# Shared batches read their transposed rows from DRAM, and the first attention steps run in another order

## What was changed

Five parts. (1) The turned rows that the router uses (h_turned) are stored to a DRAM tensor h_kept for each batch and loaded into hT, which has four buffers now, by SyncE's queue; ScalarE's norming, TensorE's transposes and ScalarE's copy of the shared branch are gone. The convolution goes to either of two PSUM banks by turns, in the item of its own number instead of the next one. (2) In the stretch after the loop the plan has another order: the routing weights of the first 14 batches come right behind step N, and the product with V of the last pair is taken out of step N+2 and put ahead of shared item 1. (3) At the start the context goes to ScalarE's queue, and the V half of Wkv too. (4) ScalarE makes the second half of the first turned rows; VectorE splits the V half of Wkv in step 0 behind the low part of Q, and does the first two parts of the layer norm of batch 1 behind the low part of K; wo is split in step 0 and 1 instead of 2. (5) TensorE runs 14 matmuls on the identity ahead of the first transposes and 4 behind them, whose results are not used.

```diff
         N = att.N
-        before = {0: [N], 1: [N + 1], 2: [N + 2, N + 3]}
         during = {2: [N + 4, N + 5], 3: [N + 6], 4: range(N + 7, N + 11), 5: [N + 11], 6: range(N + 12, N + 15),
                   7: range(N + 15, N + 19), 8: [N + 19]}
         reads = {3: [N + 6], 5: [N + 11], 6: [N + 14]}
-        items = []
-        for i in range(EARLY):
-            items += [("attend", n) for n in before.get(i, ())]
-            if i == 2:
-                items += [("reads", N + 3), ("weights", slice(0, WEIGHED))]
+        items = [("attend", N), ("weights", slice(0, WEIGHED)), ("shared", 0), ("gate", 0),
+                 ("attend", N + 1), ("soon", N + 2), ("shared", 1), ("late", N + 2), ("gate", 1),
+                 ("attend", N + 3), ("reads", N + 3)]
+        for i in range(2, EARLY):
             items.append(("shared", i))
...
+        def load_turned(b):
+            sp.wait_ge(att.h_out, 16 * (b + 1))
+            if b >= 4:
+                sp.wait_ge(gu_full, b - 3)
+            sp.dma_start(hT[:, b % 4, :, PAD:PAD + SQ], h_kept[b]).then_inc(hT_in[b % 4], 16)
+
+        def shared(i):
+            if 4 <= i + 3 < B:
+                load_turned(i + 3)
+
+        for b in range(4):
+            load_turned(b)
...
-        def rows(b):
-            if b >= 2:
-                act.wait_ge(t_full, b - 1)
-            act.wait_ge(shift_ready, 1 if QT * b < WEIGHED else 2)
-            for t in range(QT):
-                n = QT * b + t
-                last = nc.scalar.activation(h_row[:, b % 2, t, :], X[:, n, :], ACT.Identity,
-                                            bias=h_shift[:, n:n + 1], scale=kept.h_rstd[:, n:n + 1])
-            last.then_inc(h_ready, 1)
...
-                act.wait_ge(t_full, i + 1)
-                if i == 0:
-                    act.wait_ge(pads_set, 2)
-                if i >= 2:
-                    act.wait_ge(gu_full, i - 1)
-                nc.scalar.activation(hT[:, i % 2, :, PAD:PAD + SQ],
-                                     pts[:].rearrange("p (k t) -> p k t", k=KD), ACT.Copy).then_inc(hT_ready, 1)
...
+            if on[0]:
+                act.wait_ge(gu_full, i + 1)
+                if i >= 2:
+                    act.wait_ge(gated_ready, i - 1)
+                nc.scalar.activation(act_sh[:, i % 2, :], pgs[i % 2][:, 0:SQ], ACT.Silu).then_inc(silu_done, 1)
...
-                pe.wait_ge(h_ready, i + 1)
-                if i:
-                    pe.wait_ge(hT_ready, i)
-                for t in range(QT):
-                    for k in range(KD):
-                        last = nc.tensor.transpose(pts[:, k * SQ + t * P:k * SQ + (t + 1) * P],
-                                                   h_row[:, i % 2, t, k * P:(k + 1) * P], ident[:])
-                last.then_inc(t_full, 1)
-            if on[1]:
-                m = i - 1
-                pe.wait_ge(hT_ready, m + 1)
-                if m:
-                    pe.wait_ge(gated_ready, m)
+                pe.wait_ge(hT_in[i % 4], 16 * (i // 4 + 1))
+                if i == 0:
+                    pe.wait_ge(pads_set, 2)
+                if i >= 2:
+                    pe.wait_ge(gated_ready, i - 1)
                 taps = [(k, j) for k in range(KD) for j in range(KS_)]
                 for n, (k, j) in enumerate(taps):
-                    nc.tensor.matmul(pgs[:, 0:SQ], kept.w_cv[:, j, k, :], hT[:, m % 2, k, j:j + SQ],
+                    nc.tensor.matmul(pgs[i % 2][:, 0:SQ], kept.w_cv[:, j, k, :], hT[:, i % 4, k, j:j + SQ],
                                      start=(n == 0), stop=(n == len(taps) - 1))
                 for k in range(KD):
-                    last = nc.tensor.matmul(pgs[:, SQ:2 * SQ], kept.w_su[:, k, :], hT[:, m % 2, k, PAD:PAD + SQ],
-                                            start=(k == 0), stop=(k == KD - 1))
+                    last = nc.tensor.matmul(pgs[i % 2][:, SQ:2 * SQ], kept.w_su[:, k, :],
+                                            hT[:, i % 4, k, PAD:PAD + SQ], start=(k == 0), stop=(k == KD - 1))
                 last.then_inc(gu_full, 1)
...
+                if k == 0 and known(j):
+                    act.wait_ge(h_out, 16 * j)
                 nc.scalar.activation(h_turned[:, k, :], H_COLS, ACT.Copy).then_inc(h_read, 1)
...
-        sp.dma_start(ctx_t[0:SC, :], ctx_in[0]).then_inc(ctx_loaded, 16)
         rows = x.rearrange("b (q p) d -> p (b q) d", p=P)
         sp.dma_start(X[:, 0:QT, :], rows[:, 0:QT, :]).then_inc(x_in, 16)
         for i, v in enumerate((ln1_g, ln1_b, ln2_g, ln2_b)):
             sp.dma_start(gb[:, i, :], v.rearrange("(k p) -> p k", p=P),
                          allow_slow_non_contiguous=True).then_inc(ln_in, 16)
-        for i in range(KD, 3 * KD):
-            k, n = i % KD, i // KD - 1
-            sp.dma_start(w_stage[i], Wkv[k * P:(k + 1) * P, n * INNER:(n + 1) * INNER]).then_inc(w_in[i], 16)
+        for k in range(KD):
+            sp.dma_start(w_stage[KD + k], Wkv[k * P:(k + 1) * P, 0:INNER]).then_inc(w_in[KD + k], 16)
...
+            at = phase(bb, u, has, TURN + 2)
+            if at:
+                j, v = at
+                sp.wait_ge(h_read, KD * j + KD)
+                sp.dma_start(h_kept[bass.ds(j, 1)].rearrange("a p k t -> p (a k) t"), h_turned[:]).then_inc(h_out, 16)
...
-            if isinstance(bb, int) and bb == 0 and u == 2:
+            if isinstance(bb, int) and bb == 0 and u == 1:
...
+    def second_rows(act):
+        n, bank, free, _ = filled("L", KD, 0, 1)
+        act.wait_ge(tables, 1)
+        act.wait_ge(ln_in, 16 * 4)
+        act.wait_ge(pj_full, n + 1)
+        nc.scalar.activation(lT32[:, 1, 0:SQ], bank[:, 0:SQ], ACT.Identity, bias=gb[:, 3, 1:2], scale=gb[:, 2, 1:2])
+        nc.scalar.activation(lT32[:, 1, SQ:SKV], bank[:, SQ:SKV], ACT.Identity, bias=gb[:, 1, 1:2],
+                             scale=gb[:, 0, 1:2]).then_inc(free, 1)
+        act.wait_ge(free, 2)
+        nc.scalar.activation(lT[:, 0, 0, 1, :], lT32[:, 1, :], ACT.Copy).then_inc(row_hi, 1)
+
     def scalar(act):
+        act.dma_start(ctx_t[0:SC, :], ctx_in[0]).then_inc(ctx_loaded, 16)
...
+        for k in range(KD):
+            act.dma_start(w_stage[2 * KD + k], Wkv[k * P:(k + 1) * P, INNER:2 * INNER]).then_inc(w_in[2 * KD + k], 16)
...
+            if i == 2 * KD:
+                second_rows(act)
...
-            if isinstance(bb, int) and bb == 0 and u == 2:
-                for i in range(2):
-                    act.wait_ge(wo_in[i], 16)
-                    copy(wo[:, 0, wo_half(i), :], wo_stage(i), ACT.Copy).then_inc(wo_hi, 1)
+            if isinstance(bb, int) and bb == 0 and u == 0:
+                act.wait_ge(wo_in[0], 16)
+                copy(wo[:, 0, wo_half(0), :], wo_stage(0), ACT.Copy).then_inc(wo_hi, 1)
             if has(0):
                 n, bank, _, _ = filled("K", PAIRS, bb, u)
                 act.wait_ge(pj_full, n + 1)
                 copy(K_hl[:, r, 0, :], bank[:, 0:SKVE], ACT.Copy).then_inc(k_hi, 1)
+            if isinstance(bb, int) and bb == 0 and u == 0:
+                act.wait_ge(wo_in[1], 16)
+                copy(wo[:, 0, wo_half(1), :], wo_stage(1), ACT.Copy).then_inc(wo_hi, 1)
...
-        for k in range(KD):
-            transposed(0, 0, k)
-            split_rows(0, 0, k, 0)
-        split_weights(range(KD, 3 * KD))
+        transposed(0, 0, 0)
+        split_rows(0, 0, 0, 0)
+        split_weights(range(KD, KD + 1))
+        dve.wait_ge(row_hi, 1)
+        dve.sem_inc(ln_chain, 1)
+        tt(lT[:, 0, 1, 1, :], lT32[:, 1, :], lT[:, 0, 0, 1, :].bitcast(F32), ALU.subtract).then_inc(lt_ready, 1)
+        split_weights(range(KD + 1, 2 * KD))
         dve.wait_ge(gates, 1)
+
+        def low_outputs(bb, u):
+            m, v = PAIRS * bb + u - LAG_AV, (u - LAG_AV) % 2
+            dve.wait_ge(ot_hi, m + 1)
+            tt(OT_hl[:, v, 1, :], ov[:, 0:SQ], OT_hl[:, v, 0, :].bitcast(F32), ALU.subtract).then_inc(ot_lo, 1)
 
         def step(bb, u, has):
             b, p, r = bb + u // PAIRS, u % PAIRS, u % 2
+            if has(LAG_AV) and not has(LAG_T):
+                low_outputs(bb, u)
...
+            late_norm = isinstance(bb, int) and bb == 0 and u < 2
+            if exists(b + 1) and exists(b) and p < 3 and not late_norm:
                 layer_norm(b + 1, p)
...
-            if has(LAG_AV):
-                m, v = PAIRS * bb + u - LAG_AV, (u - LAG_AV) % 2
-                dve.wait_ge(ot_hi, m + 1)
-                tt(OT_hl[:, v, 1, :], ov[:, 0:SQ], OT_hl[:, v, 0, :].bitcast(F32), ALU.subtract
-                   ).then_inc(ot_lo, 1)
+            if isinstance(bb, int) and bb == 0 and u == 0:
+                split_weights(range(2 * KD, 3 * KD))
+            if has(LAG_AV) and has(LAG_T):
+                low_outputs(bb, u)
             if has(0):
                 _, bank, free, _ = filled("K", PAIRS, bb, u)
                 dve.wait_ge(k_hi, PAIRS * bb + u + 1)
                 tt(K_hl[:, r, 1, :], bank[:, 0:SKVE], K_hl[:, r, 0, :].bitcast(F32), ALU.subtract
                    ).then_inc(free, 1)
```

(124 more changed lines are left out.)

10 lines of the change are left out of this document (4 added, 6 removed).

## The computation

```python
x = x + tanh(g_xattn[0]) * attention(ctx_1024, layernorm(x), ...)
x = x + tanh(g_ffn[0]) * ffn(layernorm(x), ...)

def attention(image_embeds, latents, ...):           # 77 context rows, 256 own rows per batch
    x = layer_norm(image_embeds, ln1_g, ln1_b)
    l = layer_norm(latents, ln2_g, ln2_b)
    q = l @ Wq
    k, v = split(concatenate([x, l], axis=1) @ Wkv, 2, axis=-1)
    w = softmax(einsum('bhqd,bhkd->bhqk', q * scale, k * scale))
    return einsum('bhqk,bhkd->bhqd', w, v) @ Wo       # heads put side by side first

def ffn(hidden, ...):                                 # 15 experts, an identity expert, top 2 of 16
    probs = softmax(flat @ router_w + router_bias)
    top_w, top_i = top_k(probs, 2)                    # top_w normed to a sum of 1
    routed = combine[:, 15:16] * flat
    for e in range(15):
        routed += combine[:, e:e+1] * (silu(flat @ gate_w[e]) * (flat @ up_w[e]) @ down_w[e])
    gate = conv1d(hidden, conv_w, padding=(2, 0))
    shared = silu(gate) * (hidden @ sh_up) @ sh_down
    return shared + routed
```

## Where the time went without the edit

| what | value |
|---|---|
| time, median of 3 runs | 1304.1 us (1301.31 to 1305.29) |
| profiled execution | 1300.85 us, span 1299.1 us |
| busy: TensorE matmul (PE), weight load (PEld) | 1233.8 us (95%), 1014.8 us (78%) |
| busy: VectorE (DVE), ScalarE (ACT), GpSimd (POOL) | 880.0 us, 787.4 us, 460.1 us |
| chain of waits by engine | PE 89%, DVE 5%, issue 2%, ACT 2% |
| PE busy in 0 to 16, 16 to 30, 30 to 52 us | 0.00, 7.88, 17.87 us |
| PE busy in 52 to 1036 us | 970.74 of 984 us |
| PE busy in 1036 to 1064, 1064 to 1104 us | 22.33 of 28, 37.90 of 40 us |
| PE busy in 1104 to 1276, 1276 to 1299.1 us | 165.95 of 172, 11.08 of 23.1 us |

### Profiler output for the unedited kernel

How to read it: one execution, slowest core, us unless ns; L and a number is a source line. 1 busy time by engine, 2 the same in 40 slices (tenths; PEclk the granted TensorE clock), 3 DMA queues, 4 the chain that set the end, 5 groups by cost and what they waited for, 6 DMA issues and landing times.

```text
span 1299.1 us, 28231 instructions
## 1 busy us (share of the span) xinstructions
PE 1233.8 (95%) x8982; PEld 1014.8 (78%) x8982; DVE 880.0 (68%) x2646; ACT 787.4 (61%) x2278; POOL 460.1 (35%) x638
## 2 busy tenths in 40 slices
PE   3899999999999999999999999999999989999996
PEld 2788888888887888788878887888888868887774
DVE  5676677777777777777777777777776645444554
ACT  2766666666666666566656665666666666444442
POOL 2422323333333333333333333333423222444554
PEclk9999999999999999999999999999999999999998
DMA  8910000000000000000000000000000151445666
GB/s 253 314 51 2 3 2 3 18 4 17 4 18 5 17 12 10 10 14 12 10 10 13 12 10 14 10 12 10 9 10 14 44 160 45 120 130 169 195 207 211
DMA packets 61839, 70.90 MB, mean 55 GB/s; under 512 B 7072, under 2 KB 56176, under 8 KB 61680
## 3 DMA queue, kind: packets, MB, share of 16 engines
q1 hardware_dynamic: 54192, 48.91, 13.1%
q0 software_dynamic: 6912, 18.95, 4.1%
q10 hardware_dynamic: 576, 1.05, 0.2%
HBM read 35.19 MB, written 33.70 MB: 53 GB/s over the span
## 4 chain that ended last, share of the span: by engine, by line
PE 89%; DVE 5%; issue 2%; ACT 2%; DMA 1%; POOL 1%; DVEq 0%; SPq 0%; POOLq 0%; ACTq 0%
PE pj L1358 28%; PE ov L1423 14%; PE st L1388 11%; PE st L1404 11%; PE yb L1484 6%; PE st L560 5%; PE pj L513 3%; PE ov L579 3%; DVE PT L1342 2%; PE st L550 2%; PE pj L516 1%; PE ov L1013 1%; PE yb L527 1%; PE st L572 1%; ACT K_hl L1181 1%
## 5 line engine op out<-in xcount | busy, mean ns | idle before, releaser
L1161 ACT ACTIVATE probs<-st,neg_max 128x333 f32<-128x333 f32 x512 | 268.8, 538 | 266.8 <-DVE neg_max L1309 238.4
L1106 POOL TENSOR_TENSOR probs<-probs,inv_sum 128x333 f32<-128x333 f32 x128 | 94.7, 740 | 654.3 <-DVE inv_sum L1320 654.3
L1309 DVE TENSOR_REDUCE neg_max<-st 128x2 f32<-128x666 f32 x256 | 205.8, 845 | 130.4 <-PE st L1404 130.4
L1423 PE MATMUL ov<-PT,V 128*64 128x256 f32 (+1 forms) x1536 | 197.8, 393 | 0.0
L1388 PE MATMUL st<-ident,probs 128*128 128x128 f32 (+1 forms) x1536 | 189.0, 272 | 0.2 <-ACT probs L1161 0.2
L1388 PEld LDWEIGHTS st<-ident,probs 128*128 128x128 f32 (+1 forms) x1536 | 176.2, 143 | 3.4 <-issue 0.8
L1404 PE MATMUL st<-K_hl,Q_hl 64*128 64x334 f32 x1536 | 152.5, 330 | 15.5 <-issue 9.5
L1342 DVE COPY PT<-st 128x512 f32<-128x512 f32 x256 | 163.7, 681 | 0.0
L1358 PE MATMUL pj<-wkv,lT 128*128 128x512 f32 (+1 forms) x576 | 158.4, 410 | 3.9 <-DVE Q_hl L1324 3.8
L1423 PEld LDWEIGHTS ov<-PT,V 128*64 128x64 f32 (+1 forms) x1536 | 100.3, 138 | 64.6 <-issue 28.4
L1404 PEld LDWEIGHTS st<-K_hl,Q_hl 64*128 64x128 f32 x1536 | 117.7, 186 | 34.5 <-issue 19.7
(11 more groups left out here) (177 smaller groups left out, 1801.1 us busy)
## 6 DMA issues: line engine op xcount, KB each, us to landing
slots_x<-zeros SPq DMA_DIRECT2D x10, 1032.0 KB, 13.8
V<-slots_x SPq DMA_DIRECT2D x80, 129.0 KB
yg<-routed_y SPq DMA_DIRECT2D x32, 256.0 KB
out<-X SPq DMA_DIRECT2D x32, 128.0 KB
X<-in_x SPq DMA_DIRECT2D x2, 1024.0 KB, 13.9
w_gu<-in_L_ffn_expert_gate_w SPq DMA_DIRECT2D x2, 960.0 KB, 8.6
w_gu<-in_L_ffn_expert_up_w SPq DMA_DIRECT2D x2, 960.0 KB, 10.3
w_dn<-in_L_ffn_expert_down_w SPq DMA_DIRECT2D x1, 1920.0 KB, 13.7
```

Source lines behind the costliest of these rows:

```text
L1106: pool.tensor_tensor(probs[:, v, 0, 0:SKV], probs[:, v, 0, 0:SKV], inv_sum[:, v, 0:1].to_broadcast([P, SKV]), ALU.mult).then_inc(normed, 1)
L1161: nc.scalar.activation(probs[:, v, i, 0:SKV], st_bank(i)[:, 0:SKV], ACT.Exp, bias=neg_max[:, v, i:i + 1], accum_out=sums[:, v, i:i + 1]).t ...
L1309: nc.vector.tensor_reduce(neg_max[:, v, 2 * i:2 * i + 2], st[i][:, :, 0:SKV], AX.X, ALU.max, negate=True).then_inc(maxed, 1)
L1423: last = mm(ov[half * HALF:(half + 1) * HALF, 0:SQ], V[0:kn, kt, head * DH:(head + 1) * DH], PT[0:kn, v, kt, half * SQ:(half + 1) * SQ], s ...
```

## Measured

Faster: a run takes 1.6% less time than it did.

The kernel after took 1282.5 us (median of 4 runs, 1280.09 to 1283.23) against 1302.7 us before: ratio 0.9837, 95% interval 0.9817 to 0.9857, so 20 us less.

What follows compares the result with a forecast made beforehand. TensorE, 95% busy and holding 89% of the chain of waits, was taken to bound both places changed. 4 + 6 + 7 = 17 us less, 1 us kept for queue waits: 1304.1 - 16 = 1288 us, from 1279 to 1298.

Steps and rivals of the forecast that it cites:

- The start: Ahead of the third scores: about 1.9 us for wo copies and 2 us for half the splits, 4 us less.
- the dummy matmuls: At the start: they fill time in which TensorE waits anyway; nothing counted for them.
- Transposes: Shared batches: each loses four transposes of 0.44 us; sixteen batches make 7 us less.
- Waits behind the loop: First shared batches: turned rows loaded and the attention's end split differently remove most of 7.4 us; 6 counted.
- the wait for ScalarE's rows: First shared batches behind the loop: TensorE waits 1.45 us for rows that ScalarE makes.
- The wait for the low outputs: First shared batches behind the loop: TensorE waits 1.65 us for the low outputs.
- The wait for the gate: First shared batches: TensorE waits 2.37 us behind the weights chain; the convolution then takes 4.52 us, later ones 2.59.
- The 1 us for a longer DMA queue: 1 us kept back from the 17 us gain for waits on the longer DMA queue.
- The rival: Turned-row loads on SyncE's queue come late, stall TensorE over 1 us per batch, about 1308 us; chance of slower 0.04.

## Review

### Why the prediction was right, and where it was not

The prediction was 1288 us, from 1279 to 1298, in three terms: 4 us from a start in which wo and half of the weight splits leave the chain, 6 us from three waits of TensorE behind the attention loop, and 7 us from the transposes of sixteen shared batches, less 1 us for a longer DMA queue. Measured were 1282.5 us, a ratio of 0.9837 (0.9817 to 0.9857), 20 us less than before. The span fell by 18.0 us: 6.5 at the start (TensorE began the scores of the third step that has any, the third scores, at 38.45 us instead of 44.95), of which 2 were lost again in the loop, 7.9 between the last scores and the first tile, and 5.7 among the expert tiles. The main cause is less work for TensorE and fewer waits of it, in three parts that were each put to the test: the parts of the start, put alone into the kernel before, gave 5.6 us; the old order behind the loop made the first tile come 6.4 us later; and the transposes put back cost 6.9 us.

There is luck in how near the number came. The start gave 2.5 us more than was counted, and the dummy matmuls, counted as nothing, kept off a loss of some 7 us in a place that the prediction does not name: without them the kernel took 1288.27 and 1289.81 us. The forecast of 1288 thus met a kernel that lacks one of the five parts.

- **Transposes: right.** With four transposes put back for each shared batch the kernel took 1288.06 us; the stage ahead of the tiles was 3.3 us longer and that of the tiles 3.1 us, 6.4 together against the 7 counted. Each batch cost 0.44 us in the chain, as read before the change. TensorE was the limit among the tiles. Ahead of them some of the work put back fell into the wait for the first tile, which went from 2.47 to 1.58 us.
- **Waits behind the loop: right in sum, one of them by another way.** With the old order of the list and the rows still from DRAM, the first tile came 6.4 us later, against the 6 that were counted. That leaves out the wait for ScalarE's rows, 1.45 us, which was among the three and which this kernel does not have; with it the term is some 8 us. The wait for the low outputs came back as 1.65 us, the same as before the change. The wait for the gate did not come back, as the convolution had moved an item earlier, but a slow convolution did: after the 1.65 us of idle time the granted clock fell to 0.50 (1.2 GHz) and the convolution took 5.47 instead of 2.75 us. A wait on TensorE was thus worth more than its length here. It need not be: in the kernel before, the convolution behind the same wait took 2.76 us.
- **The start: the mis-sized term, 4 us forecast and 6.5 measured at the third scores.** The step that failed is that the wo copies and the splits were taken for the whole of what paces the start. With the context's load put back ahead of X the third scores came at 42.06 instead of 38.45 us: that 77 KB load, and the 1 MB of Wq issued in the same moment, had held X's landing at 8.3 us, and X now came at 4.1 us. Moving the context was worth up to 3.6 us, and what had been counted gave the other 2.9 us (44.95 to 42.06). As X came 1.0 us later with the context put back than before the change (9.29 against 8.29 us), up to 1 us of the 3.6 belongs to what had been counted, which is then 2.9 to 3.9 us and near the 4. So what was missing is the wait for X. It was open to see in the trace of before: VectorE's first instruction stood idle for 8.29 us for X.
- **The dummy matmuls: counted as nothing, and measured as 6.8 and 6.9 us, by a way nobody had in mind.** They don't make the start faster: without them the third scores came 1.2 us earlier in the one pair and 0.95 later in the other, and the V projection took 1.66 us as with them. But without them the times rose by that much. The largest part in the traces lies in one step of each batch, in which VectorE waits for the scatter of routed rows: these steps took 4.4 and 6.4 us in all above their length in the kernel before, against 1.5 and 0.8 us with the dummies. Without the dummies an instruction fetch falls into that scatter in 11 of 13 batches, and in 2 to 4 of 13 with them. The first tile, too, waited 1.2 us longer in both, and there too a fetch fell into the last scatter ahead of it. The rest differs from one execution to the next, as in the last section. In the kernel before a fetch fell into the scatter as often, but no step grew: it took the stores of the turned rows as well, which the change brought in. So the dummies avoid a collision of the change's own making. As far as the traces go, the instructions of the 18 dummies (36 matmul records in the trace, with a weight load each) shift TensorE's program against the blocks in which it is fetched, and what is gained is that the fetch misses the moment. That they do it by their number and not by their work was not tried (as many other instructions would tell). The Trainium skill, "Runtime: NRT & Kernel Launch", section "Instruction fetch mechanics", says that a program is fetched in blocks of 16 KiB by the sequencer's own DMA queue, at a cost that is mostly hidden. The trace agrees on the blocks (1.38 MB in 84 packets, 16.4 KB each), and not on the cost in this place.
- **The 1 us for a longer DMA queue: near in size, wrong in place.** The loads of turned rows landed in 3.3 us and made nobody wait. Their stores run beside the scatters: with both a store and a fetch the wait for a scatter was 0.90 to 2.76 us, with a fetch alone 0.49 to 1.64, with a store alone 0.54 to 1.10, with neither about 0.5. In the kernel after that cost 1.5 us of the start's gain in the profiled execution and 0.1 us in a second one.
- **The rival did not come.** Loads that come late and stall TensorE by 1 us in each batch would have given about 1308 us. The loads go out at least three batches ahead, and no convolution waited for one.
- **What stays open.** With the old order the times rose by some 10 us where the stages show 6.4; the profiled execution was the fastest of its five. And one store two steps later in SyncE's program was meant to part store and scatter, but as SyncE waits for nothing else there, both still went out together, so whether a store in another place would do without the dummies is not tested.

### What to carry to other kernels

Look first at what the very first instruction of each engine waits for: a load that every later step needs should be issued ahead of all else; here moving 77 KB was worth about as much as the rearranged work behind it. On the engine that binds, work taken away comes off nearly in full, and a wait may cost more than its length if the clock falls behind it. Where a kernel gets faster or slower in a part that no edit touched, compare the same step over all iterations and look at the granted clock and at what shares the DMA engines there, an instruction fetch included, before an edit is praised or blamed.

### What the hardware showed that was not expected

- The step behind the loop's back edge (48, 64, 80 and 96 of 128) took either 7.8 or about 9.4 us, in each kernel and in no fixed pattern: 7.80, 9.42, 9.38, 9.38 before; 9.40, 7.81, 9.21, 9.37 after. Step 112, the first behind the loop, took 7.81 and 7.82. One execution so differs from the next by a few times 1.6 us. The difference is TensorE's clock. Ahead of all 44 such steps in the eleven traces TensorE stood idle for 2.3 to 2.9 us. Behind 33 of them the granted clock fell to 0.50 for a while, and these are the steps of 9.1 us and more; behind the other 11 it stayed at 1.00, and these took 7.8. Stretches of steps 48 and 64 of the kernel after, with TensorE's clock as the third number from the end (ahead of it busy time and count of TensorE's matmuls and weight loads, VectorE, ScalarE and GpSimd, behind it the DMA share and GB/s):

```profile
392.00:396.00 4.00, 4.00 (x27) 2.48 (x28) 3.29 (x11) 2.19 (x8) 0.00 (x0) 0.68 0.03 8
...
521.50:525.50 4.00, 4.00 (x36) 3.12 (x35) 3.38 (x11) 2.58 (x10) 0.00 (x0) 1.00 0.04 8
```

- The idle time itself stands beside a fetch: in all 44 places a packet of 16 KB on queue q8 starts 2.7 to 3.3 us ahead of the scores that end it. The Trainium skill, "Runtime: NRT & Kernel Launch", section "Instruction fetch mechanics", says that a taken branch breaks the sequential fetch and can stall the engine until the target has been fetched. The traces agree with that, but no run here tests it.
- After 2.47 us of idle time ahead of the first tile the granted clock was 0.52 from 1093 to 1096 us, nearly all of it at 1.2 instead of 2.4 GHz, and the first tile's products took 2.02 us instead of 1.03:

```profile
1080.00:1089.00 9.00, 9.00 (x44) 7.81 (x42) 5.41 (x29) 5.87 (x11) 4.28 (x6) 1.00 0.36 118
1089.00:1093.00 4.00, 0.92 (x6) 0.41 (x4) 1.70 (x5) 0.00 (x0) 0.00 (x0) 1.00 0.44 132
1093.00:1096.00 3.00, 3.00 (x10) 2.40 (x9) 1.07 (x5) 0.28 (x1) 0.00 (x0) 0.52 0.39 88
```

When the same kernel was profiled again, 2.36 us of idle time stood there, the clock stayed at 1.00, the products took 1.11 us, and the tiles were 1.4 us shorter in all.

- One instruction fetch of 16 KB beside a scatter and a store of 256 KB took VectorE's wait for that scatter from about 0.65 to some 2 us in the kernels without dummies, though it is one packet of 329.
